# Layer 2's modulation limits moved from the layer's opening into units 6 to 11, and its first expert weights taken seven steps sooner

## The edit

Two edits of the plan; no engine's instructions for a phase differ. The modulation of layer 2's batch b leaves "leftovers" at the layer's opening and becomes a side generator that starts at step 100 + 24 b (units 6 to 11), at half pace. And in "first_tokens" of layer 2 the first "getw" follows "getx" without seven steps between, which also brings the next ones forward; layer 1 keeps its seven.

```diff
         do("getx", l, 0)
-        yield from wait(7)
+        yield from wait((7, 0)[l])
         do("getw", l, 0)
...
         do("zQK")
         yield
-        for b in range(NB):
-            do("modsgn", 1, b)
-            do("modabs", 1, b)
-            yield
         for q in (1, 2):
...
+    def modulation(b):
+        do("modsgn", 1, b)
+        yield
+        do("modabs", 1, b)
...
-             (59, past_prep())]
+             (59, past_prep())] + [(100 + 24 * b, modulation(b)) for b in range(NB)]
```

## The computation

```python
mod = (_silu(L1_c) @ L1_wmod).reshape(L1_c.shape[0], 6, 1, -1)
sa, ca, ga, sb, cb, gb = (mod[:, 0], mod[:, 1], mod[:, 2], mod[:, 3], mod[:, 4], mod[:, 5])
ga = (2 * (ga >= 0) - 1) * jnp.maximum(jnp.abs(ga), 0.25)   # sign times a lower limit
gb = (2 * (gb >= 0) - 1) * jnp.maximum(jnp.abs(gb), 0.25)
h = _layernorm(x, axis=-1) * (1 + ca) + sa
x = x + ga * _L1_attn_ref(h, ...)        # self attention, then attention over past states
h = _layernorm(x, axis=-1) * (1 + cb) + sb
x = x + gb * _L1_ffn_ref(h, ...)         # 8 experts, top 2 per token
```

## The kernel as it stood

| what | value |
|---|---|
| median of 3 runs | 1027.3 us (1019.36 to 1034.4) |
| the profiled execution | 1022.77 us, span 1021.0 us |
| PE, DVE, ACT, POOL busy | 902.5, 756.6, 588.6, 263.9 us |
| 365 to 385 us: PE, DVE, POOL busy | 1.57, 0.00, 16.88 us of 20 |
| granted TensorE clock at 385 to 390, 390 to 395, 395 to 400 us | 0.50, 0.77, 1.00 |
| POOL busy at 440 to 480 and 480 to 560 us | 2.07 of 40, 6.49 of 80 us |

### One profiled run, no edit

How to read it: one execution, slowest core, us unless ns; L and a number is a source line. 1 busy time by engine, 2 the same in 40 slices (tenths; PEclk the granted TensorE clock), 3 DMA queues, 4 the chain that set the end, 5 groups by cost and what they waited for, 6 DMA issues and landing times.

```text
span 1021.0 us, 17579 instructions
## 1 busy us (share of the span) xinstructions
PE 902.5 (88%) x6094; PEld 552.5 (54%) x6094; DVE 756.6 (74%) x2094; ACT 588.6 (58%) x1292; POOL 263.9 (26%) x400
## 2 busy tenths in 40 slices
PE   8899999978869938899999999998999997999991
PEld 7556665545669613344333533452443434899991
DVE  6888888885465626787989798969879764775683
ACT  2466666544555306688888777777678554333330
POOL 6123333363214283200010101002043130030173
PEclk8899999997999968799999999999989979899996
DMA  4336300010112000000000000000430002021132
GB/s 124 98 94 193 84 22 22 13 40 22 37 49 69 25 15 16 1 1 1 2 1 1 2 1 1 1 1 1 161 105 24 1 21 63 27 60 46 42 89 63
DMA packets 53040, 41.77 MB, mean 41 GB/s; under 512 B 5590, under 2 KB 44886, under 8 KB 52952
## 3 DMA queue, kind: packets, MB, share of 16 engines
q1 hardware_dynamic: 38504, 29.04, 9.8%
q0 software_dynamic: 3072, 6.30, 2.1%
q10 hardware_dynamic: 11376, 5.32, 1.8%
HBM read 22.55 MB, written 14.16 MB: 36 GB/s over the span
## 4 chain that ended last, share of the span: by engine, by line
PE 59%; DVE 26%; POOL 5%; issue 5%; ACT 3%; DMA 1%; DVEq 1%; POOLq 0%; ACTq 0%
PE pv L1483 12%; PE ring L1446 8%; PE ring L1348 7%; PE st L1461 7%; DVE M L1770 6%; PE ring L1584 5%; DVE M L1777 4%; PE st L1571 4%; DVE ring L1774 3%; PE ring L1359 2%; PE ring L1408 2%; PE st L1577 2%; PE ring L1369 2%; PE pv L1577 2%; ACT Et L1222 1%
## 5 line engine op out<-in xcount | busy, mean ns | idle before, releaser
L1222 ACT ACTIVATE Et<-st 128x512 f32<-128x512 f32 (+3 forms) x768 | 376.2, 550 | 148.2 <-PE st L1461 146.4
L1777 DVE TENSOR_REDUCE M<-ring 128x1 f32<-128x512 f32 x256 | 161.4, 682 | 58.7 <-PE ring L1446 37.4
L1770 DVE TENSOR_REDUCE M<-ring 128x2 f32<-128x512 f32 x256 | 160.3, 681 | 19.4 <-PE ring L1446 18.7
L1774 DVE CUSTOM_DVE_ANT_0 ring<-ring,maskw 128x128 f32<-128x128 f32 (+3 forms) x256 | 121.7, 511 | 25.0 <-PE ring L1446 23.5
L1483 PE MATMUL pv<-Et,Va 128*32 128x512 f32 (+3 forms) x1024 | 124.4, 542 | 1.2 <-POOL Et L1061 1.2
L1348 PE MATMUL ring<-ident,QK 128*128 128x128 f32 x512 | 84.8, 291 | 34.7 <-DVE M L1777 26.7
L1446 PE MATMUL ring<-Kbd,Qa 128*128 128x128 f32 (+3 forms) x256 | 90.7, 379 | 10.0 <-DVE M L1774 7.3
L1061 POOL TENSOR_SCALAR_AFFINE_SELECT Et<-Et 128x256 f32<-128x256 f32 x128 | 54.6, 428 | 142.1 <-ACT Et L1222 140.6
L1348 PEld LDWEIGHTS ring<-ident,QK 128*128 128x128 f32 x512 | 59.3, 146 | 59.1 <-DVE M L1777 34.4
L1461 PE MATMUL st<-Qb,Kbd 128*128 128x512 f32 (+3 forms) x256 | 85.8, 356 | 3.5 <-ACT Et L1222 3.3
L1446 PE MATMUL ring<-RKT,Qa 32*128 32x512 f32 x256 | 80.1, 503 | 5.4 <-DVE M L1770 3.0
(11 more groups left out here) (245 smaller groups left out, 1484.1 us busy)
## 6 DMA issues: line engine op xcount, KB each, us to landing
Yd<-Yt ACTq DMA_DIRECT2D x76, 64.0 KB, 1.5
Xs<-Xd SPq DMA_DIRECT2D x16, 256.0 KB, 2.9
L1W<-in_L1W SPq DMA_DIRECT2D x2, 2048.0 KB, 12.0
Kbd<-Ksb SPq DMA_DIRECT2D x60, 64.0 KB, 2.0
Xd<-zero SPq DMA_DIRECT2D x6, 512.0 KB, 3.7
W<-in_L0W SPq DMA_DIRECT2D x8, 258.0 KB, 4.2
W<-in_L0W SPq DMA_DIRECT2D x8, 256.0 KB, 4.5
Xd<-zero SPq DMA_DIRECT2D x4, 448.0 KB, 4.7
```

What stands on the lines that cost most here:

```text
L1222: e.activation(Et[s // 2 % 4][:, j % 2, q0:512], st[s % NST][:, q0:512], ACT.Exp, scale=SCALE).then_inc(exp_done, 1)
L1770: e.tensor_reduce(M[i][:, t, j, :], bank(ph)[:, :].rearrange("p (two n) -> p two n", two=2), AX.X, ALU.max).then_inc(mx_red, 1)
L1774: e.tensor_tensor_reduce(bank(ph)[:, 0:n], bank(ph)[:, 0:n], maskw[:, 512 - n:512], 1.0, -3e38, ALU.add, ALU.max, M[i][:, t, j, 0:1]).then ...
L1777: e.tensor_reduce(M[i][:, t, j, 0:1], bank(ph)[:, 0:n], AX.X, ALU.max).then_inc(mx_red, 1)
```

## A guess before measuring

The prediction took GpSimd to bound layer 2's opening and VectorE the start of its experts. It summed 1027.3 - 20 (wait) - 2 (half clock) + 1 (delayed GpSimd work) - 3 (end) to about 1003 us, 80% range 993 to 1012.

## On the chip

Faster: a run takes 2.9% less time than it did.

The changed kernel takes 992.54 us, the median of ten runs (984.88 to 997.81), and the kernel before, now with ten runs, 1022.63 us (1018.11 to 1034.4): the ratio is 0.9707 with a 95% interval of 0.9676 to 0.9738, a gain of 30 us.

A forecast was written before the change was run, and what follows sets the result against it.

The forecast's parts named there:

- The modulation lies on the path, some 20 us go: Layer 2's opening: GpSimd's 20.65 us of modulation delays batch 1's rstd power, VectorE idles 20.59 us; some 20 us go.
- Half clock after the pause costs 2 us: Layer 2's opening: after its pause TensorE runs at half clock, four transposes taking 1.11 us; 2 us counted as gain.
- The modulation in units 6 to 11 costs 1 us: Units 6 to 11: modulation returns, 5.2 us per batch, on a nearly idle GpSimd; delayed small work costs 1 us.
- The feared way to slower: Modulations delay next batches' query and key copies 21 us, expert products the last batch 5; near 1031 us, slower 0.03.
- The end gives 3 us: Layer 2's experts: earlier weight copies partly fill TensorE's 6.29 us wait for the third tile; 3 us counted as gain.
- the products ahead of the gate: Layer 2's experts: first products now precede the last batch's gate; in the slower case they hold it up 5 us.
- The base: Whole kernel before the change: 1027.3 us, from which the prediction's sum starts.

## Review

### Why the prediction was right about the opening and too small about the end

**The main cause.** Of the 30 us some 21 come from the opening of layer 2 and some 10 from its end, as measured one at a time, each with an interval of 7 to 8 us either way. At the opening VectorE sat idle for 20.59 us, waiting for one small power on GpSimd that normalizes batch 1, because GpSimd runs its instructions in order and had 20.65 us of modulation (signs and limits needed only much later) ahead of it. At the end VectorE's copies of the third expert tile's weights and, right behind them, its gating of the first tile stood behind the last batch's residual and normalization, and TensorE had nothing to do for 6.29 us. With the modulation alone moved the kernel took 1002.29 us where the kernel before took 1023.61. With all the modulation left at the opening and only the power put between its halves (and the work behind it packed closer), it took 1003.47: the order on GpSimd was the cost, not its load (of which a few microseconds at most could be hidden there, as a later pause of 3.27 us is missing in that run). With the first expert weights and products alone moved forward, it took 1013.65.

**"The modulation lies on the path, some 20 us go": right.** The power is ready at 364.58 us, where 364.7 had been forecast, and VectorE's wait for it is gone.

**"Half clock after the pause costs 2 us": too large, and made good by chance.** Before, the granted clock was 0.50 from 386 to 392 us, after TensorE's pause of 19.59 us; after, it is 1.00 from 366 to 385, with no such pause. From VectorE's first reduction behind its wait to the four operations that use the power, 8.80 us pass before (385.41 to 394.21) and 7.39 after (365.48 to 372.87): 1.4 us. A kernel with the same pause (the one with only the copies of weights moved) took 7.68, so that by it the pause's half clock costs 0.3. Yet from the last normalization of layer 1's attention to the first of layer 2's the opening gains 23.4 us, 2.6 more than the power's 20.79. Most of that is a later stretch, from the first of eight buffers that GpSimd clears to that normalization, which took 21.19 us before and 19.00 after. Both kernels have one more pause of TensorE there, 3.27 us, and the slow matmuls behind it last about 10 us before (the clock is 0.50 from 418 to 424) and about 4 us after. This is not the change's doing: the kernel with only the copies moved, its opening left as it was, took 19.07 us for the stretch, and the one with the modulation alone moved took 20.54. The Trainium skill, "TensorE: Matmul & The Clock Gate", in its part on the clock gate, has a clock of 2.4 GHz that is halved or not by how busy the engine has lately been. The trace agrees behind the pause, with four transposes at 1.11 us where they take 0.66 at full clock; but in both kernels they took 1.11 us at 363 us too, where TensorE had been busy for 1.70 of the 2 us before, and what halved the clock there is open.

**"The modulation in units 6 to 11 costs 1 us": it cost nothing that shows.** The normalizations of attention in layer 2 come 23.54 us earlier than before ahead of units 6 to 11, the attention units beside which it now runs, and 23.42 us earlier behind them, a loss of 0.1 us. The feared way to slower, 21 us of delayed query and key copies, did not come about.

**"The end gives 3 us": the step that failed.** The weights taken sooner, alone, which brings the first products forward too, gave 10.0 us (1013.65 us), and the expert stage, from the last normalization of attention to the end, took 157.7 us instead of 167.3. The prediction took the third tile's weights for the thing waited for, since the trace named them as what ended the hole of 6.29 us, counted part of the hole, and held the products ahead of the gate for a cost. It was the other way round. With the weights copied early and the products left in their places the kernel took 1023.62 us, no gain: TensorE then waited 4.28 us for the first tile's gating on VectorE, which stood behind the last batch's residual and normalization. With copies and products both moved, the gating goes first, TensorE has tiles to work on while VectorE does the residual, the whole hole closes, and with it the half clock behind it (0.54 from 868 to 874 us before, 1.00 in the same place with copies and products moved). The prediction had the row with 2.07 us for eight products, where 1.06 is usual, and did not count how long that state lasted. The products moved without the copies were not run, so what they alone are worth is open.

**The base.** The prediction's sum started from 1027.3 us, the median of three runs that lay between 1019.36 and 1034.4; with more runs the kernel before has 1022.6 to 1023.6. That is 3.7 to 4.7 us of the miss of 10.5. The rest is the end, counted with 3 us, where the expert stage gained 8.4 in the whole change and 9.6 with the weights alone; against the kernel with the modulation alone moved, whose stage also begins at half clock, the whole change gains 11.2. At the opening 20 + 2 - 1 = 21 us had been counted, and 21.3 were measured with the modulation alone moved: the sum is right although two of its terms are not. The two parts measured alone, 21.3 and 10.0 us, make 1023.61 - 31.3 = 992.3 us, and the whole change was measured at 992.54. That they meet so closely is luck in part: single traces differ by some microseconds in stretches that the change doesn't touch, as in the changed kernel's, which is 23.5 us ahead at the first normalization of layer 2's attention and only 20.3 us at the last.

### What to carry to other kernels

Where engines run one common order, look ahead of every small operation that another engine waits for: a power of 1.05 us cost 20 us because of what stood before it, and moving either the work or the power cured it. When a row names what ended a wait, ask what would have ended it next: the weights' copies ended the hole, but the gating stood right behind them; moving the copies alone gained nothing, moving copies and products closed it. For a hole on TensorE, read from the durations of the matmuls that follow whether half clock comes behind it, and count it only as far as other engines wait for them: at the opening it cost 0.3 to 1.4 us.

### What the runs showed of the hardware that was not expected

An operation of VectorE on 128x16 integers, which takes 0.18 us elsewhere, took 3.76 us while GpSimd cleared buffers next to it. Timelines of VectorE, then of GpSimd, kernel after:

```profile
375.21 0.18 DVE L1632 TENSOR_SCALAR QK<-M 128x16 int32<-128x16 int32 x1
...
390.50 3.76 DVE L1632 TENSOR_SCALAR QK<-M 128x16 int32<-128x16 int32 x1
```

```profile
390.44 0.53 POOL L1074 MEMSET RV<- 128x512 f32 x1
...
393.70 0.53 POOL L1076 MEMSET kst<- 128x512 f32 x1
```

It begins beside the first of eight clears and ends at 394.26, with the last (394.23). TensorE pauses for 3.27 us and runs at half clock behind it. The kernel before has the same 3.76 us, so this is no part of the difference. In the kernel with the power between the halves of the modulation, GpSimd reaches the clears later (396.43 us), and the same operation, now 4 us ahead of them, takes 0.36 us; the pause of 3.27 us isn't there.

```profile
392.37 0.36 DVE L1633 TENSOR_SCALAR QK<-M 128x16 int32<-128x16 int32 x1
```

The Trainium skill, "SBUF — State Buffer", under "Who interferes with whom", says that such scalar operations of VectorE can take the port pair that GpSimd uses, and that whichever comes second is blocked in full. The durations here agree with it, and show one thing more: the operation was held through all eight clears of 0.53 us, not through one.
